# Attention and a quantised gated FFN on one core: who issues the last two stores, and when GpSimd makes the last two scales

### What does this kernel compute?

```python
x = x + xattn(layernorm(x), ctx)             # 4 x 256 x 256; ctx 4 x 256 x 128, softmax attention
x = x + ffn(layernorm(x))                    # hidden width 1024

def ffn(x):
    return bit_linear(silu(bit_linear(x, gate)) * bit_linear(x, val), out)

def bit_linear(x, w, b):                     # 8-bit rows, ternary weights
    scale_x = 127 / clip(max(abs(x), axis=-1), 1e-5)
    x_dq = clip(round(x * scale_x), -128, 127) / scale_x
    gamma_w = clip(mean(abs(w)), 1e-5)
    w_dq = clip(round(w / gamma_w), -1, 1) * gamma_w
    return x_dq @ w_dq.T + b
```

### Which lines change?

SyncE's list ends with the store of tile 5; the stores of tiles 6 and 7 go to the end of ScalarE's list. In GpSimd's list the scales of tiles 6 and 7, which stood last, move ahead of the residual adds of tiles 2 and 3. No instruction of arithmetic is added or taken away.

```diff
@@ sync
-            turn(5); store(0); store(1); store(2); store(3); store(4); store(5); store(6); store(7)
+            turn(5); store(0); store(1); store(2); store(3); store(4); store(5)
             sp.wait_ge(stored, 16 * T)
@@ gpsimd
-            scale_out(4); scale_out(5); add_residual(2); add_residual(3); add_residual(4); scale_out(6);
-            scale_out(7)
+            scale_out(4); scale_out(5); scale_out(6); add_residual(2); scale_out(7); add_residual(3);
+            add_residual(4)
@@ scalar
+            def store(t):
+
+                act.wait_ge(late_done, t - LATE + 1)
+                act.dma_start(out_t[:, t, :], res[:, t, :]).then_inc(stored, 16)
+
-            scale_product(3); widen(5); p_round_half(0); scale_product(4); p_copy_half(0); p_copy_half(1)
+            scale_product(3); widen(5); p_round_half(0); scale_product(4); p_copy_half(0); p_copy_half(1);
+            store(6); store(7)
```

### Where does the old version spend its time?

How to read it: one execution, slowest core, us unless ns; L and a number is a source line. 1 busy time by engine, 2 the same in 40 slices (tenths; PEclk the granted TensorE clock), 3 DMA queues, 4 the chain that set the end, 5 groups by cost and what they waited for, 6 DMA issues and landing times.

```text
span 59.3 us, 1140 instructions
## 1 busy us (share of the span) xinstructions
PE 51.3 (87%) x298; PEld 32.7 (55%) x301; DVE 48.2 (81%) x122; ACT 47.6 (80%) x84; POOL 44.9 (76%) x102
## 2 busy tenths in 40 slices
PE   1999998899999699929899988899999997979910
PEld 1768866468888478613323634333473752759800
DVE  3249859897999799996998989898999997997150
ACT  0723929989999999979999685999999999798700
POOL 4970002798789888798779978989999999999900
DMA  0789999999993000000002001299270199920573
GB/s 0 161 232 369 409 339 409 408 407 411 397 400 136 0 17 0 0 6 0 6 0 44 0 0 32 57 180 174 51 137 0 31 185 178 242 72 0 176 235 120
DMA packets 11070, 8.92 MB, mean 150 GB/s; under 512 B 7605, under 2 KB 9141, under 8 KB 11065
## 3 DMA queue, kind: packets, MB, share of 16 engines
q1 hardware_dynamic: 10912, 8.72, 47.5%
q10 hardware_dynamic: 152, 0.14, 1.3%
HBM read 6.04 MB, written 1.05 MB: 120 GB/s over the span
## 4 chain that ended last, share of the span: by engine, by line
POOL 30%; PE 26%; issue 17%; DVE 12%; ACT 9%; POOLq 0%; ACTq 0%
POOL h L344 6%; PE psO L940 5%; PE psT L753 5%; POOL r_cols L276 4%; PE psV L763 3%; DVE nmax L467 3%; PE psG L763 3%; PE psH L940 3%; PE psT L778 3%; POOL rstd L311 3%; ACT o_early L723 3%; DVE x L485 3%; POOL pgam L325 2%; POOL res L372 2%; POOL w_int L409 2%
## 5 line engine op out<-in xcount | busy, mean ns | idle before, releaser
L572 DVE TENSOR_REDUCE pmax<-prod 128x1 f32<-128x1024 f32 x8 | 9.7, 1210 | 0.1
L707 ACT ACTIVATE sil<-psG,s_gv 128x1024 f32<-128x1024 f32 x8 | 8.9, 1112 | 0.6 <-PE psG L874 0.2
L556 DVE TENSOR_TENSOR prod<-psV,sil 128x1024 f32<-128x1024 f32 x7 | 8.5, 1221 | 0.9 <-ACT sil L707 0.5
L859 PE MATMUL psG<-ter_gate,hT 128*128 128x512 bf16 x31 | 8.0, 378 | 0.8 <-ACT sil L707 0.7
L886 PE MATMUL psV<-ter_val,hT 128*128 128x512 bf16 x26 | 7.0, 381 | 0.2 <-issue 0.2
L940 PE MATMUL psO<-ter_out,pT 128*128 128x256 bf16 x48 | 6.2, 273 | 0.7 <-ACT o_early L723 0.7
L940 PEld LDWEIGHTS psO<-ter_out,pT 128*128 128x128 bf16 x48 | 4.4, 98 | 2.4 <-DVE pT L599 0.8
L281 POOL TENSOR_SCALAR ve<-mv 128x2 f32<-128x2 f32 (+1 forms) x3 | 0.6, 197 | 6.0 <-DVE mv L463 5.9
L694 ACT ACTIVATE hT<-psH,unshift 128x256 bf16<-128x256 f16 x8 | 3.8, 475 | 1.5 <-PE psH L842 1.4
L859 PEld LDWEIGHTS psG<-ter_gate,hT 128*128 128x128 bf16 x32 | 2.7, 96 | 4.0 <-issue 2.0
L644 ACT ACTIVATE prob<-psT,nmax 128x256 f32<-128x256 f32 x8 | 3.7, 479 | 1.1 <-DVE nmax L467 1.1
(11 more groups left out here) (142 smaller groups left out, 144.9 us busy)
## 6 DMA issues: line engine op xcount, KB each, us to landing
w_gate<-in_w_gate SPq DMA_DIRECT2D x2, 512.0 KB, 5.1
x<-in_x_tok SPq DMA_DIRECT2D x4, 256.0 KB, 6.3
w_val<-in_w_val SPq DMA_DIRECT2D x2, 512.0 KB, 7.2
xt_sb<-in_x_T SPq DMA_DIRECT2D x4, 256.0 KB, 7.8
w_out<-in_w_out SPq DMA_DIRECT2D x2, 512.0 KB, 8.9
out_x<-res SPq DMA_DIRECT2D x8, 128.0 KB, 1.8
ctx_sb<-in_ctx_T SPq DMA_DIRECT2D x2, 128.0 KB, 2.8
ctx_sb<-in_ctx_T SPq DMA_DIRECT2D x1, 256.0 KB, 6.0
```

The lines of the kernel that those rows point to most:

```text
L556: nc.vector.tensor_tensor(prod[:, t % P_RING, :], psV[:], sil[:, t % S_RING, :], ALU.mult).then_inc(prod_done, 1)
L572: nc.vector.tensor_reduce(pmax[:, t:t + 1], prod[:, t % P_RING, :], AX.X, ALU.max, apply_absolute_value=True).then_inc(pmax_done, 1)
L707: nc.scalar.activation(sil[:, t % S_RING, :], psG[:], ACT.Silu, scale=s_gv[:, t, 0:1]).then_inc(sil_done, 1)
L859: nc.tensor.matmul(psG[:, c * HC:(c + 1) * HC], hT[:, t, k, :], w_ter[0][:, k * HID + c * HC:k * HID + (c + 1) * HC], start=(k == 0), stop ...
```

### How long did it take before?

| | |
|---|---|
| median of 3 runs | 60.69 us (60.51 to 61.3) |
| the profiled execution's own time | 60.99 us |
| its span in the trace | 59.3 us |
| PE / DVE / ACT / POOL busy | 87% / 81% / 80% / 76% |
| stores `out_x<-res` | 8, 128 KB each, median 1.8 us from issue to landing |

### Did it help?

The kernel now needs 0.8% more time.

The changed kernel took 61.40 us (median of 16 runs, 60.72 to 61.85) against 60.80 us for the kernel before (16 runs, 60.25 to 61.6). The ratio is 1.008 with a 95% interval of 1.0052 to 1.0108: slower by 0.49 us (0.008 x 60.8), clear of the noise and within 2%. The ratios here leave out the executions that the chip's slower state disturbed, so they differ a little from the ratio of the medians (61.40 to 60.80). A single execution of either kernel lies up to 0.8 us from its median, so the profile shows where a mechanism acts, and the ratios say what it costs.

What follows compares the result with a forecast made beforehand. The prediction took TensorE's last product, VectorE's last residual add and the store behind it to end the kernel. It summed 60.69 - 0 (no gain on that path) + 0.15 (delayed stores) to about 60.8 us, range 60.3 to 61.3.

Steps and rivals of the forecast that it cites:

- No gain on the last add: VectorE's residual adds: tile 6's add 0.4 us sooner, but tile 7's still waits for TensorE until 56.56 us; zero gain.
- No gain from the second queue: Last store's issue: SyncE issues it at 57.1 us, at once behind the add, so its queue does not hold tile 7 back.
- The cost of the delayed stores: Stores at the end: tile 4's store 0.65 us later, tile 5's behind it; last landing 0 to 0.4 us later, estimate 0.15.
- The way to a faster kernel: Last store: two queues fill each other's gaps, tile 7's store lands 0.4 us sooner, 60.3 us; over 2% faster given 0.09.

### Why the outcome was near the prediction, and which term was too small

**The cause.** GpSimd makes the scales of tiles 6 and 7, 0.66 us of work, ahead of the residual adds of tiles 2 to 4. Those adds feed stores, and the stores of tiles 4 and 5 then fall into the time of the last store, on which the kernel ends. The new order alone, all stores with SyncE, gave 1.0064; the moved stores alone gave 0.9992; both together 1.008, and 1.0053 in a second comparison. With the stores of tiles 4 and 5 left out, the kernel before stood at 0.9975 and the changed one at 0.9968. So the order costs its time through those two stores: their absence is worth 0.15 us or nothing in the kernel before (0.0025 x 60.98, with an interval that includes no difference) and about 0.5 to 0.7 us in the changed one (1.0053 or 1.008, less 0.9968; these were measured in different sessions, each against the kernel before). With all stores on SyncE the price shows as a late issue of the last store, 0.42 us after its data were ready; with the last two on ScalarE, as a landing after 1.9 to 2.0 us where it takes 1.7 without those two stores.

**No gain on the last add: right.** The forecast was that the add of tile 6 would come 0.4 us sooner and the add of tile 7 not at all, since it waits for TensorE. It came 0.43 us sooner relative to the last add (0.87 us ahead of it instead of 0.44), and the last add began 0.02 us after TensorE's last product, as before.

**No gain from the second queue: right.** The last store was issued 0.03 us after its data were ready, on ScalarE (57.57 against 57.54 us) as on SyncE (57.09 against 57.06):

```profile
57.09 0.39 SPq L244 DMA_DIRECT2D out_x<-res  x1
```

With the stores alone moved the time did not change (ratio 0.9992).

**The cost of the delayed stores: right in kind, too small.** The forecast took the residual add of tile 4 as 0.65 us later, by the work put ahead of it. That was right: GpSimd began this part of its list 0.30 us later than before and ended that add 0.91 us later, so 0.6 us is the order's. What counts is where the add ends before the end of the last add: 1.40 us in the kernel before, 0.97 and 0.79 us in two traces of the changed one. The four last stores were then to end no later than before if they moved without a gap, 0.4 us later if with gaps; the estimate was 0.15 us, for a time of 60.8 us. This term was mis-sized. What was measured is 0.49 us, with an interval of 0.32 to 0.66, and 0.32 us in the second comparison (0.0053 x 61.01, interval 0.06 to 0.58). On the 60.69 us from which the forecast started 0.49 makes 61.2 us, inside the range of 60.3 to 61.3; the median itself was 61.4 us, beside a kernel before at 60.8 in the same comparison. The step that failed is that stores without a gap cost nothing. In the changed kernel there is no gap from 57.4 to 59.1 us, and yet the last store lands 1.9 us after its issue, and 2.0 us in the second trace; without the stores of tiles 4 and 5 it lands 1.7 us after.

**The way to a faster kernel: absent.** That the two queues fill each other's gaps and the last store meets an emptier path was given as 0.4 us sooner. The path was fuller. The Trainium skill, "DMA: Bandwidth & Descriptors", section "Issuing engines are not separate DMA queues", says that DMAs started by the scalar, sync or gpsimd engine run on the same 16 DMA engines and interleave, and that issuing from several engines saves only the issuing time. The runs agree on both halves. The changed kernel's four stores share one stretch at 314 to 382 GB/s between its ends, save for one slice of 273. And the saving appears only where SyncE is behind: with the new order and all stores on SyncE the last store went out 0.42 us after its data were ready; on ScalarE, 0.03 us. In the kernel before SyncE was not behind, so there was nothing to save.

**What stays open.** The ratios put the cost at 0.49 and 0.32 us; behind the last add the traces of the changed kernel show 0.1 us of it in one execution and 0.26 us in another. That the rest is the same crowding is argued, not shown. The profiled execution was also 0.48 us later at the last add. 0.21 us of that arose at a DMA transpose, where ScalarE waited 0.49 us in the kernel before, 0.70 and 0.51 us in two traces of the changed kernel, and 0.67 us with the stores alone moved; it comes and goes in one kernel. 0.27 us arose at the loads, ahead of everything that the change moved. Here the traces leave a doubt: in all four with GpSimd's new order the last add begins later (56.96 to 57.52 us) than in all four with the old one (56.22 to 56.79). The changed kernel without the stores of tiles 4 and 5 speaks against the order as its cause: in its trace, an execution 0.5 us above its median, the last add begins at 57.04 us, and yet its ratio, 0.9968, shows no slowdown. Nor was it tried how much of the price each of the two stores carries.

### What carries over to other kernels?

Work that is moved ahead "for free" on an engine off the path delays what stood there. If that feeds a DMA, look where its data land in time: the last store pays for every store that is pushed into its window. Before moving stores to a second queue, read how long after its data the last store is issued (here 0.03 us); only that time can be saved, for the data share the same engines. And where a term has bounds of 0 to 0.4 us and nothing in the profile shows slack, do not take a value from its lower half.

### What was not expected of the hardware?

SyncE's issue of a store is itself a cost when stores bunch: 0.33 us when spaced, 0.43 to 0.45 us each when they follow one another. Four of them, the first at 0.33, took 1.80 us with the steps between, more than the 1.7 us that a lone store needs to land. A store's data begin nearly 0.8 us after its issue (issued at 57.56, data from 58.35 us), so four stores issued from 56.6 to 57.6 us could still keep the DMA engines busy without a gap from 57.4 us on.
